# The front of the first FFN: where the router sits, who makes the identity, and the order of pieces and steps

### What is the reference?

```python
# x: 4 sequences x 256 tokens x 256 channels
x = x + 0.5 * ffn(layernorm(x))
x = x + attention(layernorm(x))          # a linear recurrence over the tokens
x = x + 0.5 * ffn(layernorm(x))

def ffn(h):
    scores = sigmoid(h @ gate_weight.T)                  # router, 16 experts
    choice = scores + bias
    # 4 groups of 4 experts: score = sum of the best two; keep 2 groups
    # top 6 experts of those; weights = scores, normed to sum 1, times 2.5
    routed = sum(comb[:, e] * (silu(h @ gate[e].T) * (h @ up[e].T)) @ down[e].T for e in range(16))   # 176 wide
    shared = (silu(h @ sg.T) * (h @ su.T)) @ sd.T                                                      # 352 wide
    return routed + shared
```

### Which lines change?

The router's 16 rows are put into the padding of the third shared gate tile, so the logits come out of that tile's gate matmuls, transposed, and two transposes turn the scores back; the separate logits matmuls, the router's DMA and the identity's DMA go. GpSimd makes the identity. The step of the third shared tile comes first. VectorE makes all low halves; GpSimd makes none. The picking of experts is rewritten with fewer operations and without the tie scan, and mixed with other work of VectorE. Pieces are loaded in the order of first use (the down piece after the next chunk's start), and the scaling of the first routed step moves to VectorE. TensorE's order of early steps changes as shown.

```diff
-PAIRS = [(0, 1), (2,)] + ...
+PAIRS = [(2,), (0, 1)] + ...
-POOL_PIECES = (2, 4, 6, 7)
+PIECE = [(0, GATE), (0, UP), (1, GATE), (1, UP), (0, DOWN)] + [
+    (c + (m != DOWN), m) for c in range(1, CHUNKS - 1) for m in (GATE, UP, DOWN)] + [(CHUNKS - 1, DOWN)]
+ROUTER_ROW = I * N_SHARED % P
-WARM_START, WARM_H, ... = 7, 3, ...
+WARM_START, WARM_H, ... = 9, 3, ...
 # GpSimd
+            nc.gpsimd.memset(ident, 0.0).then_inc(ident_zeroed, 1)
+            pool.wait_ge(ident_zeroed, 1)
+            nc.gpsimd.affine_select(out=ident, in_=ident, pattern=[[-1, P]], compare_op=ALU.not_equal, fill=1.0, base=0,
+                                    channel_multiplier=1).then_inc(ident_set, 1)
-            for i in POOL_PIECES:
-                ...
-                nc.gpsimd.tensor_tensor(w_lo[:, off:off + n], raw[:, i % RAW, 0:n], w_hi[...], ALU.subtract)
-            for s in range(STEPS_1):
-                if routed(s):
-                    scale(s)
+            for s in range(LATE[0] + 1, STEPS_1):
+                scale(s)
 # ScalarE
-            act.dma_start(ident, ident_d).then_inc(ident_loaded, 16)
+            act.dma_start(cst[:, 0:C_ROUTE_END], c_d[:, 0:C_ROUTE_END]).then_inc(route_c_loaded, 16)
...
+                    act.wait_ge(g_done, 1)
+                    nc.scalar.activation(score_t, G[0][ROUTER_ROW:ROUTER_ROW + E, 0:SEQ], ACT.Tanh, scale=0.5)
 # VectorE: route(again, midway, later)
+                step(nc.vector.scalar_tensor_tensor(out=ch, in0=tanh, scalar=0.5, in1=bias_half..., ...))
+                # pair maxima and sums, group scores, which groups are beaten
                 midway()
+                # per token half: listed, max, match_replace
                 later()
+                # chosen = (left == -BIG) * score; total; reciprocal
+                # comb_wide[:, t] = chosen * scale, spread in the same operation
 # VectorE: order of the front
+            nc.vector.tensor_copy(piece(w_hi, 0), raw[:, 0, 0:piece_at(0)[1]]).then_inc(first_hi_done, 1)
+            piece_low(0)
             h_low(False)
-            for i in (0, 1, 3):
-                piece_low(i)
-            route(False, lambda: product(0), lambda: product(1), lambda: it_low(0))
+            piece_low(1)
+            piece_low(2)
+            def first_product():
+                product(0)
+                piece_low(3)
+            route(False, first_product, lambda: product(1))
+            it_low(0)
             it_low(1)
+            piece_low(4)
             product(2)
             piece_low(5)
+            piece_low(6)
             product(3)
+            scale_first()
             it_low(2)
+            product(4)
+            piece_low(7)
+            it_low(3)
             piece_low(8)
...
 # TensorE
-            pe.wait_ge(ident_loaded, 16)
+            pe.wait_ge(ident_set, 1)
...
-            logits()
-            for s in range(STEPS_1):
-                if s == 4:
-                    turn_weights()
-                gate_up(s, 0)
-                gate_up(s, 1)
-                if s == 4:
-                    down(1)
-                if s == 3:
-                    down(0)
-                elif s > 3:
-                    down(s - 2)
+            gate_up(0, GATE)      # tile 2: high by high first, then waits for the low halves
+            gate_up(1, GATE, turn_score)
+            gate_up(0, UP)
+            gate_up(1, UP)
+            for s in (2, 3):
+                gate_up(s, GATE)
+                gate_up(s, UP)
+            down(0)
+            down(1)
+            turn_weights()
+            for s in (4, 5):
+                gate_up(s, GATE)
+                gate_up(s, UP)
+            down(2)
+            down(3)
+            for s in range(6, STEPS_1):
+                gate_up(s, GATE)
+                gate_up(s, UP)
+                down(s - 2)
```

More of the change, by code:

```diff
@@ L55 @@
 OWN, PRE = range(2)
-PAIRS = [(0, 1), (2,)] + [(t, t + 1) for t in range(SHARED_TILES, TILES - 2, 2)] + [(TILES - 2,), (TILES - 1,)]
+PAIRS = [(2,), (0, 1)] + [(t, t + 1) for t in range(SHARED_TILES, TILES - 2, 2)] + [(TILES - 2,), (TILES - 1,)]
 STEPS_1 = len(PAIRS)
@@ L62 @@
 LATE = (2, 3, 4)
-POOL_PIECES = (2, 4, 6, 7)
+GATE, UP, DOWN = range(3)
+PIECE = [(0, GATE), (0, UP), (1, GATE), (1, UP), (0, DOWN)] + [
+    (c + (m != DOWN), m) for c in range(1, CHUNKS - 1) for m in (GATE, UP, DOWN)] + [(CHUNKS - 1, DOWN)]
+ROUTER_ROW = I * N_SHARED % P
+assert ROUTER_ROW % 32 == 0 and ROUTER_ROW + E <= P and SHARED_TILES * P - I * N_SHARED >= E
+PICKED = 6 + 2
+BIG = 3.0e38
 TABLE_LOADS = 6
-WARM_START, WARM_H, WARM_NORM, WARM_MIX, WARM_OUT, WARM_H2 = 7, 3, 11, 1, 14, 3
+WARM_START, WARM_H, WARM_NORM, WARM_MIX, WARM_OUT, WARM_H2 = 9, 3, 11, 1, 14, 3
 N_F0, N_F1, N_A0, N_A1, N_O, N_F2 = range(6)
@@ L146, in columns @@
         def columns(part, c, gu):
-            off, n = piece_at(3 * c + gu)
-            n += K * E * (c == 0 and gu == 0)
+            off, n = piece_at(piece_of(c, gu))
             return part[:, off:off + n].rearrange("p (k n) -> p k n", k=K)
-        def router(part):
-            return columns(part, 0, 0)[:, :, CHUNK[0] * P:]
         def piece(part, i):
             off, n = piece_at(i)
-            if i == 0:
-                return columns(part, 0, 0)[:, :, 0:CHUNK[0] * P]
             return part[:, off:off + n]
-        router_raw = sb("router_raw", [P, K, E])
         raw = sb("raw", [P, RAW, WIDE * K])
@@ L307, in routed, with scaled_before @@
             return s > STEPS_1 + 1 or s < STEPS_1 and PAIRS[s][0] >= SHARED_TILES
-        def routed_before(s):
-            return sum(routed(q) for q in range(s))
+        def scaled_before(s):
+            return sum(routed(q) for q in range(LATE[0] + 1, s))
         def width(s):
@@ L315, in wait_split @@
         def wait_split(engine, i):
[L317 to L320, removed]
+            engine.wait_ge(lo_done, i + 1)
         def wait_all_split(engine):
-            engine.wait_ge(lo_pool_done, len(POOL_PIECES))
-            engine.wait_ge(lo_done, PIECES - len(POOL_PIECES))
+            engine.wait_ge(lo_done, PIECES)
         @block.sync
@@ L358, in _ @@
             nc.gpsimd.memset(decay_t[:, :, 0:1], 0.0).then_inc(dt_set, 1)
+            nc.gpsimd.memset(ident, 0.0).then_inc(ident_zeroed, 1)
+            pool.wait_ge(ident_zeroed, 1)
+            nc.gpsimd.affine_select(out=ident, in_=ident, pattern=[[-1, P]], compare_op=ALU.not_equal, fill=1.0, base=0,
+                                    channel_multiplier=1).then_inc(ident_set, 1)
             for part in (v_hi, v_lo):
                 nc.gpsimd.memset(part[:, :, 0:1].bitcast(F32), 0.0).then_inc(pads_set, 1)
-            for i in POOL_PIECES:
[L364 to L367, removed]
+            for t in range(2):
+                nc.gpsimd.memset(listed[:, t, 0:2], BIG).then_inc(listed_set, 1)
+            pool.wait_ge(route_c_loaded, 16)
+            nc.gpsimd.tensor_scalar(bias_half[:], bias, 0.5, None, ALU.add).then_inc(bias_done, 1)
             def scale(s):
@@ L482, in piece_high @@
                 act.wait_ge(raw_loaded[i % RAW], 16 * (i // RAW + 1))
[L483 to L486, removed]
+                nc.scalar.copy(piece(w_hi, i), raw[:, i % RAW, 0:n]).then_inc(hi_done, 1)
             def silu(s):
@@ L533, in _ @@
             load_table(0, ACT.Silu)
-            act.wait_ge(router_loaded, 16)
-            nc.scalar.copy(router(w_hi), router_raw[:]).then_inc(router_hi_done, 1)
             h_high(False)
-            for i in (1, 2, 3):
-                piece_high(i)
+            piece_high(1)
             route(False)
-            piece_high(4)
+            piece_high(2)
             silu(0)
-            piece_high(5)
             silu(1)
-            piece_high(6)
+            piece_high(3)
+            sigmoid(False)
             it_high(0)
             it_high(1)
-            piece_high(7)
+            piece_high(4)
             silu(2)
-            piece_high(8)
+            piece_high(5)
+            piece_high(6)
             silu(3)
-            piece_high(9)
             act.wait_ge(cb_turned, 1)
@@ L555, in _ @@
             it_high(2)
+            piece_high(7)
             silu(4)
             it_high(3)
+            piece_high(8)
+            silu(5)
+            piece_high(9)
+            it_high(4)
             piece_high(10)
-            for s in range(5, STEPS_1):
+            for s in range(6, STEPS_1):
                 silu(s)
@@ L645, in step @@
                 ins.then_inc(route_step, 1)
+                return steps[0]
             def so_far():
@@ L690, in piece_low @@
                     dve.wait_ge(first_hi_done, 1)
[L691 to L694, removed]
+                nc.vector.tensor_tensor(piece(w_lo, i), raw[:, i % RAW, 0:n], piece(w_hi, i).bitcast(F32),
                                         ALU.subtract).then_inc(lo_done, 1)
@@ L726, in it_low, with route @@
                                         ALU.subtract).then_inc(it_lo_done, 1)
[L728 to L734, removed]
```

(150 more changed lines are left out.)

147 lines of the change are left out of this document (67 added, 80 removed).

### Where does the old version spend its time?

How to read it: one execution, slowest core, us unless ns; L and a number is a source line. 1 busy time by engine, 2 the same in 40 slices (tenths; PEclk the granted TensorE clock), 3 DMA queues, 4 the chain that set the end, 5 groups by cost and what they waited for, 6 DMA issues and landing times.

```text
span 137.4 us, 2364 instructions; the slowest of 8 cores (135.3 to 137.4 us)
## 1 busy us (share of the span) xinstructions
PE 124.8 (91%) x866; PEld 116.9 (85%) x866; DVE 91.5 (67%) x183; ACT 62.3 (45%) x114; POOL 52.1 (38%) x50
## 2 busy tenths in 40 slices
PE   5499999199999999999998899998798999999992
PEld 5389999199999999999998699987498888888991
DVE  0664889994997996666746769999463796312341
ACT  3665653904557636564229876930005432231220
POOL 2007624607465324653255227886700004331210
PEclk9999999959999999999999999999999999999999
DMA  4999991002987673497000000000000000000001
GB/s 98 218 272 260 305 320 56 0 2 69 341 235 229 199 205 107 124 260 300 3 5 0 0 0 0 5 2 0 2 0 0 0 5 0 0 0 0 5 0 38
DMA packets 4475, 12.60 MB, mean 92 GB/s; under 512 B 752, under 2 KB 1520, under 8 KB 4336
## 3 DMA queue, kind: packets, MB, share of 16 engines
q1 hardware_dynamic: 4176, 12.25, 30.5%
q10 hardware_dynamic: 288, 0.20, 0.5%
HBM read 12.32 MB, written 0.13 MB: 91 GB/s over the span
## 4 chain that ended last, share of the span: by engine, by line
PE 66%; DVE 13%; POOL 7%; ACT 4%; DMA 4%; issue 3%; ACTq 0%; POOLq 0%; DVEq 0%
PE Y L1010 8%; PE Y L1011 7%; PE Y L1012 7%; PE G L1056 4%; DMA ident<-in_ident 4%; PE U L1056 4%; POOL raw L419 4%; PE G L1010 4%; PE U L1010 3%; PE G L1012 3%; PE G L1011 3%; PE U L1012 3%; PE U L1011 3%; PE G L1060 2%; PE U L1060 2%
## 5 line engine op out<-in xcount | busy, mean ns | idle before, releaser
L708 DVE TENSOR_TENSOR inter<-sil,U 128x512 f32<-128x512 f32 (+2 forms) x21 | 13.2, 628 | 19.4 <-PE T L1072 10.4
L1010 PE MATMUL Y<-w_hi,turned_sb 128*128 128x256 f32 x75 | 22.3, 298 | 3.4 <-DVE turned_sb L725 3.3
L493 ACT ACTIVATE sil<-G 128x512 f32<-128x512 f32 (+2 forms) x21 | 11.6, 552 | 27.3 <-PE G L1012 17.7
L694 DVE TENSOR_TENSOR w_lo<-raw,w_hi 128x1024 fp32r<-128x1024 f32 (+2 forms) x17 | 21.4, 1286 | 1.8 <-ACT w_hi L486 1.8
L1011 PE MATMUL Y<-w_hi,turned_sb 128*128 128x256 f32 x75 | 21.6, 288 | 0.0
L1012 PE MATMUL Y<-w_lo,turned_sb 128*128 128x256 f32 x75 | 21.6, 288 | 0.0
L382 POOL TENSOR_TENSOR sil<-sil,cb 128x512 f32<-128x512 f32 (+1 forms) x9 | 14.3, 1587 | 18.5 <-ACT sil L493 18.5
L486 ACT CAST w_hi<-raw 128x1024 fp32r<-128x1024 f32 (+2 forms) x20 | 19.0, 964 | 2.8 <-DMA raw<-in_w 2.7
L1010 PEld LDWEIGHTS Y<-w_hi,turned_sb 128*128 128x128 f32 x75 | 14.6, 195 | 4.0 <-DVE turned_sb L725 4.0
L382 POOL TENSOR_TENSOR sil<-sil,comb 128x512 f32<-128x512 f32 (+1 forms) x5 | 5.4, 1075 | 26.8 <-DVE comb L814 14.8
L366 POOL TENSOR_TENSOR w_lo<-raw,w_hi 128x1024 fp32r<-128x1024 f32 (+1 forms) x4 | 9.6, 2391 | 15.6 <-ACT w_hi L486 15.6
(11 more groups left out here) (180 smaller groups left out, 292.2 us busy)
## 6 DMA issues: line engine op xcount, KB each, us to landing
raw<-in_w SPq DMA_DIRECT2D x15, 512.0 KB, 5.8
aw<-in_aw SPq DMA_DIRECT2D x1, 1280.0 KB, 9.0
raw<-in_w SPq DMA_DIRECT2D x3, 384.0 KB, 6.2
raw<-in_w SPq DMA_DIRECT2D x3, 256.0 KB, 2.9
cst<-in_consts SPq DMA_DIRECT2D x1, 514.5 KB, 5.6
x<-in_x ACTq DMA_DIRECT2D x1, 128.0 KB, 3.1
x<-in_x SPq DMA_DIRECT2D x1, 128.0 KB, 2.9
power_t<-in_decay_rows SPq DMA_DIRECT2D x1, 128.0 KB, 5.5
```

The costliest lines, as they stand in the source:

```text
L493: nc.scalar.activation(sil[:, s % SR, 0:n], G[s % 2][:, 0:n], ACT.Silu).then_inc(sil_done, 1)
L694: nc.vector.tensor_tensor(piece(w_lo, i), src, piece(w_hi, i).bitcast(F32), ALU.subtract).then_inc(lo_done, 1)
L708: nc.vector.tensor_tensor(inter[:, s % NR, 0:n], sil[:, s % SR, 0:n], U[s % 2][:, 0:n], ALU.mult).then_inc(inter_done, 1)
L1010: nc.tensor.matmul(out, m_h, w_h, start=first, stop=False)
```

### How fast was the old version?

| | before |
|---|---|
| median (lowest, highest), us | 139.34 (138.67, 139.74) |
| profiled execution: its own time, us | 139.17 |
| profiled execution: span of the slowest core (all cores), us | 137.4 (135.3 to 137.4) |
| TensorE busy, us (share) | 124.8 (91%) |
| VectorE busy, us | 91.5 (67%) |
| ScalarE busy, us | 62.3 (45%) |
| GpSimd busy, us | 52.1 (38%) |
| mean granted TensorE clock, slowest core | 0.985 |

### Did it help?

Run time went down by 4.6%.

The changed kernel takes 132.78 us (132.58 to 133.21, 4 runs) against 139.25 us: ratio 0.9541, 95% interval 0.9504 to 0.9578. It is 6.5 us faster. The forecast was 132.4 us, in a range of 130.0 to 135.6.

What follows compares the result with a forecast made beforehand. TensorE was taken to bound the first FFN, with only its losses before 37 us winnable: 3.4, 2.9 and 1.7 us, 8.0 in all, against about 1 us of new waits, from 139.25 to 132.4 us, range 130.0 to 135.6.

Steps and rivals of the forecast that it cites:

- the gains: TensorE losses before 37 us in the first FFN, to be won back: 3.4, 2.9 and 1.7 us, 8.0 us in all.
- the losses: New short waits of TensorE near the first up and down steps, about 1 us in all.
- The start: Before the first gate matmul (12.14 us): gates should start near 8.7 us, held by VectorE's first low half; 3.4 us won.
- The wait and the clock after it: TensorE's 2.9 us stand for the first product's low half, then clock 0.82 over 9.5 us costing 1.7 us; both go.
- such steps: VectorE's expert-picking steps, one 2.31 us beside a GpSimd subtraction: should shrink to some 0.2 us, ending the 2.9 us wait.
- three stretched steps: On VectorE: they give back about 6.4 us, against four low halves (4.8 us) and one scaling taken over.
- new short waits: TensorE near the first up and down steps, as VectorE's chain arrives about when TensorE does: about 1 us in all.
- The strongest way to the other side: VectorE's longer list makes TensorE wait several times, clock falls once or twice: 141.5 us; slower by over 1% had chance 0.03.

### Why was the prediction right, and where its steps were off?

The main cause is what the prediction named: in the first FFN, TensorE lost nearly all its time in the first 37 us, and the change takes most of that away. Count the 450 gate, up and down matmuls of the first FFN on the slowest core: when the 150th ends, the changed kernel is 8.8 us ahead of the kernel before, at the FFN's end 6.75 us, and the measured time fell by 6.5 us (139.25 to 132.78). That the forecast of 132.4 us came so near is partly luck: the gains were forecast 0.8 us too small (8.0 against 8.8) and the losses 1.1 us too small (1.0 against 2.1).

*The start: 3.4 us were forecast from the identity made on the core and the router inside a gate tile, 3.7 us were measured (at the 30th and at the 60th matmul).* The size is right, the split was left open, and the runs give it: with the 12 logits matmuls put back in the changed kernel it took 135.91 us (3.1 us more), with the identity by DMA in the changed kernel 133.46 us (0.7 us more). The gates were forecast to start near 8.7 us, held by the first low half; they start at 7.83 us with high by high, and stand for that low half until 8.82 us. The transposes' earlier start is worth little because VectorE has to make the first weight piece's halves before the input's low half anyway. The logits cost as much as they did because a matmul of 16 columns goes at the pitch of one of 256 columns: 0.21 us for both at the lower clock, 0.11 us at full clock. The Trainium skill ("TensorE: Matmul & The Clock Gate", section "LDWEIGHTS (loading the stationary operand)") says that a weight load's time goes by its columns; its formula gives an estimate of 107 ns for 128. The 0.11 us at full clock agree, the 0.21 us at the lower clock are twice that; that the weight load sets this pitch was not tested. The two more matmuls that keep TensorE busy before the transposes (9 instead of 7) were not tried alone either.

*The wait and the clock after it: 4.6 us were forecast (2.9 and 1.7), and 5.1 us were won between the 60th and the 150th matmul.* That GpSimd's subtractions had stretched the picking, and that the wait and the lower clock followed from it, is shown: with four low halves of the changed kernel put back on GpSimd and nothing else, a picking operation takes 2.23 us again, TensorE waits 2.2 us, its granted clock is 0.62 from 16 to 20 us (the wait ends at 16.94 us), and the time is 135.25 us, 2.5 us more. The rule is in the Trainium skill ("SBUF — State Buffer", section "Who interferes with whom"): a VectorE operation with two inputs in SBUF and a GpSimd operation that reads SBUF exclude each other for a whole instruction. The trace of that run agrees: the held operation ended 0.05 us after GpSimd's, while products with one input in PSUM ran beside other subtractions of GpSimd in 0.68 and 0.69 us.

*The step that holds only in part: "With GpSimd's subtractions gone, such steps should shrink to some 0.2 us, and the wait goes."* The steps shrink and that wait goes, but the time comes only in the company of other parts. In the kernel before with the four low halves on VectorE and nothing else, no picking operation took over 0.25 us, yet TensorE waited 3.1 and 1.6 us for the low halves of the next gate and up pieces, the clock fell to 0.59 after it, and the time was 140.24 us, no gain. With the next gate and up pieces ahead of the down piece it was 137.22 us, with the first scaling on VectorE too 136.93 us. From the 60th to the 150th matmul these two kernels take 2.1 and 2.6 us less than the kernel before, so of the 5.1 us some 2.6 are left, which come with the shorter picking and the new order of steps; no run took those apart.

*A term that was too large: three stretched steps were to give VectorE back 6.4 us.* In the kernel before they are these, with the product that follows the first one:

```profile
14.34 2.37 DVE L759 TENSOR_TENSOR choice<-score,cst 128x32 f32<-128x32 f32 x1
17.67 0.69 DVE L708 TENSOR_TENSOR inter<-sil,U 128x512 f32<-128x512 f32 x1 [0.96 <-PE U L1012]
...
19.79 2.39 DVE L786 TENSOR_TENSOR beats<-beats,cst 128x64 f32<-128x64 f32 x1
...
24.45 2.31 DVE L746 TENSOR_TENSOR rt<-rt 128x32 f32<-128x32 f32 x1
```

After the first, VectorE still stands 0.96 us for TensorE, so its stretch delayed nothing. The other two, 4.7 us together where their like take 0.22 and 0.19 us, delay the low half of the first product.

*The term that was mis-sized: about 1 us of new short waits, near the first up and down steps.* Past the 150th matmul 2.1 us are given back, later than forecast. GpSimd's scaling from the fourth step on still holds VectorE (operations of 1.79 and 2.31 us where their like take 0.69 and 1.21), and VectorE, with more low halves to make, has no slack there to hide it (busy 7.98 of 8 us from 28 to 36 us). By an estimate from the pitch of the matmuls 1.4 of the 2.1 us lie there, and a wait of 0.4 us lies near 60 us. That the scalings cost this is read from the trace; no run moved them.

*The strongest way to the other side* was a VectorE list so long that TensorE waits several times and its clock falls again, at 141.5 us. It did not happen here, but the kernel before with the low halves moved alone did just that, at 140.24 us: with the pieces in the new order as well it came to 137.22 us.

### What carries over to other kernels?

Moving work off an engine that holds another pays where the list that receives it is in the order in which the consumer asks; moved alone, it may only shift the wait to the next consumer. Small matmuls were priced here by their count, not their columns (16 columns went at the pitch of 256), so 12 little ones in front of everything are best folded into the padding of a tile that is multiplied anyway. And look for what a start really waits for: transposes that started 2.0 us later, with the identity by DMA, cost 0.7 us, because VectorE's chain ran beside them.

### What did the runs show of the hardware?

A VectorE operation with both inputs in SBUF that is caught by a subtraction or scaling of GpSimd takes as long as GpSimd still needs, however small it is: with four low halves put back on GpSimd, one of 128x32 elements took 2.23 us beside a subtraction of 2.37 us, instead of 0.19 us.

The clock near the start differs by core, and in these runs the pitch of the matmuls tells it better than the clock's records: before, the slowest core is recorded at 1.00 from 7 to 17 us, while its matmuls of 256 columns go at 0.21 us, twice the 0.11 us of 2.4 GHz. They reach the 0.11 us only between 13.8 and 17.4 us on the eight cores. After, they do so by 8.1 to 9.7 us on seven cores, and at 13.2 us on the slowest, which shows a clock of 0.58 from 9.0 to 13.1 us. That core had stood 0.65 and 0.49 us at its first gate matmuls; but core 1 stood 0.47 and 0.49 us and had the full pitch from 9.65 us, so why the slowest got it late stays open. Little of that lead lasts: the 60th matmul begins at 17.7 us there and at 16.5 to 17.5 us on the others, which wait 0.9 to 1.6 us at an up step for VectorE's next low half.
